# A new order of work between two expert loops, dummy products on TensorE and a drain on GpSimd

## The diff under test

GpSimd gets a drain between its last row scatter and the second expert loop. TensorE gets a helper that multiplies ones by ones (512 columns wide, result unused, into a bank that nothing reads any more), called at four places behind the last convolution: 4, 2, 6 and 32 products. The order of work changes on TensorE, ScalarE and VectorE. What is computed stays the same.

```diff
 # GpSimd
             for k in range(UNITS):
                 scatter_rows(k)
+            pool.drain()
             mixture(1)
 # TensorE
+            def keep_busy(n):
+                for _ in range(n):
+                    pe.matmul(bank[4][:, :], ones[:, :], ones[:, None, :].to_broadcast([P, 4, P]), start=True, stop=True)
...
-            convolve(0, 3, (0,))
             for g in (0, 1):
                 logits(1, 0, g)
-            convolve(0, 3, (1, 2))
+            convolve(0, 3)
...
             convolve(1, 0, (2,))
+            turn_half("CT", 1, "conv", 2)
             for g in (2, 3):
                 logits(1, 0, g)
-            turn_half("CT", 1, "conv", 2)
             convolve(1, 1, (0,))
...
             turn_tokens(1, 1, 1)
+            logits(1, 1, 0)
             convolve(1, 2, (2,))
-            for g in (0, 1):
-                logits(1, 1, g)
+            logits(1, 1, 1)
             convolve(1, 3, (0,))
...
             turn_back(1, 3)
+            keep_busy(4)
             rank(3)
             turn_tokens(1, 1, 3)
+            keep_busy(2)
             logits(1, 1, 3)
+            keep_busy(6)
             rank(4)
+            keep_busy(32)
             mixture(1)
 # ScalarE
             normalise_rows(0, (1,))
-            turned_tokens(1, 0, (2, 3))
+            turned_tokens(1, 0, (2,))
             prepare(1, 2)
+            turned_tokens(1, 0, (3,))
             root(*row_norm(1))
 # VectorE
             prepare(1, 2)
+            place_unit(0)
             row_scales(1)
-            place_unit(0)
             pad(1, 2)
             choose_unit(1)
+            add_choices(1, 3)
+            variances("conv3", 1, 1e-6)
             weigh_unit(1)
-            prepare(1, 3)
+            scales("conv3", 1)
+            apply("conv3", 1)
...
             choose_unit(3)
+            add_convolved(1, 3)
             place_unit(3)
+            convolved_statistics(1, 3)
+            variances(*row_norm(4), 1e-5)
             weigh_unit(3)
-            convolved(1, 3)
-            row_scales(4)
+            scales(*row_norm(4))
             choose_unit(4)
```

## What the kernel has to compute

```python
x = x + conv3x3_grouped(_ln_c(x), kernel, bias)    # 16 images of 16x16, 128 channels, 8 groups, SAME
t = _to_tokens(x)                                  # 4096 tokens of 128
h = _ln_t(t)
logits = h @ Ws + bs                               # 8 experts
probs = softmax(logits); route = argmax(probs)
y = gelu(h @ W1[route] + b1[route]) @ W2[route] + b2[route]
t = t + y * max(probs)
```

## Where the time went without the edit

| what | value |
|---|---|
| time, median of 3 runs (lowest to highest) | 514.98 us (513.77 to 516.63) |
| profiled execution, its own time / its span | 517.0 us / 515.0 us |
| busy share of the span: PE, PEld, DVE, ACT, POOL | 79%, 70%, 55%, 56%, 45% |
| first expert loop ends on PE | about 280 us |
| GpSimd's last fetch | 361.93 us |
| second expert loop on PE | 425.00 to about 503.2 us |
| PE busy in 372 to 402 us | nearly all of it |
| PE busy in 405 to 415 / 415 to 425 us | 3.29 / about 0 us |
| PE's granted clock at 405 to 406 / 407 to 408 / 414 to 425 / 431 to 432 us | 1.00 / 0.50 / 0.50 / 1.00 |

### Profiler output for the unedited kernel

How to read it: one execution, slowest core, us unless ns; L and a number is a source line. 1 busy time by engine, 2 the same in 40 slices (tenths; PEclk the granted TensorE clock), 3 DMA queues, 4 the chain that set the end, 5 groups by cost and what they waited for, 6 DMA issues and landing times. The chain is left out here.

```text
span 515.0 us, 11081 instructions
## 1 busy us (share of the span) xinstructions
PE 408.1 (79%) x2851; PEld 359.6 (70%) x2851; DVE 284.1 (55%) x1041; ACT 289.9 (56%) x728; POOL 233.4 (45%) x250
## 2 busy tenths in 40 slices
PE   2999999547699999999997017987889509999990
PEld 2566769546599999899997015665667408999990
DVE  6968446888244444444444244737674543667660
ACT  4584655853366666666664022135356717888880
POOL 2006400055445454444542777777365732455551
PEclk9999899755599999999999557988889757999996
DMA  7910000020122222322222112221672253333310
GB/s 196 311 58 0 0 1 2 1 124 41 33 65 66 67 67 62 72 62 66 67 64 55 51 52 53 55 52 52 196 240 74 103 155 106 106 103 101 101 43 0
DMA packets 44800, 40.20 MB, mean 78 GB/s; under 512 B 7637, under 2 KB 39642, under 8 KB 44512
## 3 DMA queue, kind: packets, MB, share of 16 engines
q1 hardware_dynamic: 37088, 24.05, 15.9%
q0 software_dynamic: 7104, 15.26, 11.2%
q10 hardware_dynamic: 576, 0.53, 0.4%
HBM read 25.51 MB, written 14.75 MB: 78 GB/s over the span
## 5 line engine op out<-in xcount | busy, mean ns | idle before, releaser
L834 PE MATMUL bank<-xgT,hidden 128*128 128x128 f32 x880 | 119.9, 281 | 0.3 <-ACT hidden L1116 0.2
L841 PE MATMUL bank<-ws,hidden 128*128 128x128 f32 x880 | 118.1, 278 | 0.5 <-issue 0.5
L834 PEld LDWEIGHTS bank<-xgT,hidden 128*128 128x128 f32 x880 | 110.5, 197 | 0.8 <-issue 0.8
L841 PEld LDWEIGHTS bank<-ws,hidden 128*128 128x128 f32 x880 | 107.8, 193 | 1.4 <-issue 0.6
L621 POOL DMA_INDIRECT xg<-rows,src x71 | 68.7, 968 | 76.3 <-PE bank L825 48.5
L582 POOL DMA_INDIRECT xd<-by_slot,pos_i x64 | 61.4, 959 | 28.7 <-issue 19.2
L1593 DVE TENSOR_SCALAR y<-bank,wt 128x128 f32<-128x128 f32 x71 | 24.9, 351 | 81.2 <-PE bank L841 80.1
L1105 ACT ACTIVATE hidden<-bank 128x512 f32<-128x512 f32 x71 | 42.4, 597 | 44.2 <-PE bank L834 44.2
L628 POOL DMA_INDIRECT result<-xd,to x39 | 38.4, 983 | 47.3 <-DVE to L1603 30.6
L1100 ACT ACTIVATE hidden<-bank,b_cols 128x128 f32<-128x128 f32 x156 | 44.6, 368 | 12.6 <-PE bank L834 12.6
L1576 DVE COPY ws<-w 128x512 f32 x110 | 49.8, 452 | 0.6 <-issue 0.6
(11 more groups left out here) (200 smaller groups left out, 729.9 us busy)
## 6 DMA issues: line engine op xcount, KB each, us to landing
w<-in_L_ffn_W SPq DMA_DIRECT2D x16, 512.0 KB, 6.1
ws<-sorted_rows SPq DMA_DIRECT2D x39, 129.0 KB, 2.1
by_slot<-y SPq DMA_DIRECT2D x71, 64.0 KB
rows<-xd SPq DMA_DIRECT2D x2, 1040.0 KB, 5.0
X<-in_x SPq DMA_DIRECT2D x8, 256.0 KB, 5.7
xg<-rows,src POOLq DMA_INDIRECT x71, 2.6
xd<-by_slot,pos_i POOLq DMA_INDIRECT x64, 2.5
sorted_rows<-void SPq DMA_DIRECT2D x5, 129.0 KB, 3.4
```

The source lines that it names most:

```text
L834: ins = pe.matmul(to_, w1_tile[t.r][:, k * P:(k + 1) * P], xgT[t.r][:, :], start=True, stop=True)
L841: ins = pe.matmul(p_y[t.r][:, 0:P], hT[t.r][:, k * P:(k + 1) * P], w2_tile[t.r][:, k, :], start=(k == 0), stop=(k == FC - 1))
```

## Forecast, written ahead of the run

The prediction took the chain ending in GpSimd's last row scatters, which the last expert loop waits for, to set the end. Order 3.0 and dummies 1.1: 515.0 - 3.0 - 1.1 = 510.9 us, range 507.3 to 514.0.

## On the chip

New time over old: 0.977, so faster.

The changed kernel takes 504.27 us (median; 503.48 to 504.3) against 515.47 us before: 11.2 us less, a ratio of 0.977 with a 95% interval of 0.9748 to 0.9793. The forecast, 510.9 us with a range of 507.3 to 514.0, had the direction, but its gain of 4.1 us is little more than a third of the measured one.

A forecast was written before the change was run, and what follows sets the result against it.

The forecast's parts named there:

- The drain: GpSimd, between last row scatter and second expert loop: it waits for work that must end anyway, costing 0 to 0.3 us.
- The order: Second half's gathers to the last expert loop: earlier padded convolution input (about 1.4 us) and earlier last logits, together about 3 us.
- The end of the routing: Before the last scatters: addition ahead of a placement gains about 0.8 us; eight logits take about 0.95 instead of 1.87 us.
- splitting the logits of one unit: Logits of unit 2, before the last scatters: splitting them keeps GpSimd's queue from taking back the about 3 us.
- The dummy products: TensorE before the last expert loop: holding the full clock into it is an even chance, 1.1 us in the mean.
- gain of 2.2 us for a full clock: Last expert loop, at half clock from 425.00 to 430.4 us: full clock from its start would give about 2.2 us.
- the forecast's bound of 9.1 us: Ahead of the last expert loop: the 32 dummy products take at most 9.1 us, ending near 418.7.
- The way to the other side: Half-clock dummies, 18 us in all, delay the last expert loop about 5 us, giving 517 us; chance of slower 0.08.

## Looking back

### Why the forecast had the direction and missed the size

The measured 11.2 us has two main causes of about equal size in the profiles: the drain took 6.0 us off the end of the program, and the new order let the second expert loop start 5.8 us earlier (0.8 us of it was given back inside the loop). By the medians of runs the drain put alone into the kernel before gave 4.2 us (3.0 to 7.6 by its interval), and the change without its drain 7.5 us (4.0 to 10.4). The dummy products gave nothing that can be seen.

**The drain, put down at 0 to 0.3 us: the step that failed most.** The forecast looked only at what a drain could cost where it stands and left the end of the program as it was. The gain is some 87 us later, at that end. The kernel before ran on for 9.5 us behind GpSimd's last scatter, the changed one for 3.5 us. The drain alone, in the kernel before, took the tail to 3.4 us and 4.2 us off the median (ratio 0.9898, 0.9854 to 0.9942); the change without it has a tail of 9.4 us. Moved ahead of the row scatters, so that 71 indirect DMAs follow it, the drain left a tail of 6.1 us; moved behind the first loop's gathers, with 135 behind it, 9.4 us, as without a drain. A picture that fits is that GpSimd owes time for indirect DMAs it has issued, and pays at the next drain or, without one, at the end of the program, when nothing else runs. Whether the debt goes by their number, their kind or the time since the drain is open. With the drain between the fetches and the scatters GpSimd stood about 5.6 us longer in place. Behind the scatters it waits 13 to 14 us for the first expert tile's result anyway, and a stop there is hidden. The trace before did show the 10.5 us between the start of the last scatter and the end of the span.

What is paid off is not seen in the records. In the Trainium skill, DMA: Bandwidth & Descriptors, section SWDGE vs HWDGE vs iDMA, GpSimd writes the descriptors of its DMAs to rings which the DMA engines then empty. A drain that has to settle those rings would fit such a debt, but no run here shows the rings, so this stays argued.

**The order, put down at 3 us: right in kind, too small.** The forecast said that the convolution of the second half's second block, (1,1), would start 1.4 us earlier, since ScalarE would reach its square root in time and the logits would stand behind the transposes. ScalarE did: VectorE's wait for it fell from 2.78 to 0.27 us. The convolution started 4.2 us earlier in the changed kernel's profile, and 6.9 us earlier in that of the change without the drain. The largest part missed is the first edit in the diff of TensorE's order, the logits ahead of convolution (0,3), which the forecast did not price. In the kernel before TensorE ran out of work at 352.5 us, stood until 355.6 us, and its granted clock was 0.50 from 355.6 to 362.4 us; a convolution's first product (nine matmuls) then took 3.95 us. With the logits first, and nothing else edited, the clock stayed at 1.00 from 350 to 365 us, the product took 2.57 us, the loop started 4.5 us earlier and the kernel took 514.67 instead of 517.67 us (ratio 0.9923, 0.9888 to 0.9958). The trace before had shown the fall in the middle of the convolutions (a mean clock of 0.66 from 355 to 365 us); the forecast priced the clock only behind them.

The other edits of order came on top. From the kernel with that one edit to the change without the drain the loop's start moves by another 3.8 us, and 3.0 us of it are there when the next convolution, (1,2), begins: the padded input comes earlier, and the product in front of it runs in 2.6 instead of 3.9 us, at the full clock.

**The end of the routing, put down at 0.8 + 0.92 = 1.7 of those 3 us: half of it, since GpSimd's queue took the rest back.** The transposes did come earlier, and their wait for VectorE fell from 2.02 to 0.41 us. The eight last logits took 1.53 us in the changed kernel's profile, not 0.95, since the clock fell to 0.50 at 401.2 us in the midst of them, in spite of the dummies ahead; in the profile of the change without the drain it held, and they took 1.06 us. But sixteen scatters, one per 1.29 us, leave GpSimd hardly a gap, so only 0.8 us of the 3.8 us above arise there. The forecast said that splitting the logits of one unit would keep that queue from taking the gain back. With the dummy products left out, the last logits took 1.88 instead of 1.06 us, and the last scatter came 126.8 us behind the first fetch instead of 127.2: no later.

**The dummy products, put down at 1.1 us in the mean of an even chance: no gain seen.** Without all 44 the kernel took 503.53 us, ratio 0.9733 (0.9665 to 0.9802), which holds the changed kernel's 0.977. That interval is 7 us wide; it is the profiles that show no gain. From its start to GpSimd's last result scatter the loop took 79.0 to 79.5 us in the four kernels without dummies and 79.4 to 80.5 us in the four with them. The step that failed is the idle stretch that the clock had to outlast. The forecast let the dummies end 3.3 us ahead of the loop (418.7 against 422). They ended 4.2 us ahead in the changed kernel's profile and 5.6 to 6.7 us ahead in the three others. In all four the clock fell 4.1 to 4.8 us behind the last dummy: in three of them while TensorE still stood idle, so that the loop began at 0.50, and in the changed kernel's 0.6 us into the loop. There it stayed at 0.50 until 425.0 us, 7.4 us into the loop, against 5.2 us without dummies, so a full clock at the first transpose bought nothing. The forecast's gain of 2.2 us for a full clock was itself read a little short, since the loop of the kernel before ran at 0.50 until 430.7 us and not 430.4.

The 32 products took 8.6 us, under the forecast's bound of 9.1 us. In the Trainium skill, TensorE: Matmul & The Clock Gate, section Wait — 56ns, not 53.3ns?, back-to-back products 512 wide start every 426.7 ns at the low and 215.7 ns at the high clock. The trace agrees: 0.43 us from one dummy to the next at 0.50, and 4.85 us for the weight loads of 23 of them at 1.00, 0.21 us each.

**The way to the other side**, dummies that run at the half clock, reach into the loop and delay it by 5 us, did not come about: they ended at 413.5 us, 4.2 us ahead of it. Its price was also too high: it doubled the convolution's 0.287 us to 0.57 us for each dummy, where those that did run at 0.50 took 0.43 us, or about 14 us for 32.

What stays open: the changed kernel's profile starts its loop 2.5 us later than those of the change without the drain or without the dummies. Its clock was at 0.50 from 340 to 350 us, where theirs was at 1.00, and the first product of convolution (0,3) took 4.19 instead of 2.57 us. Of the six kernels profiled with the logits first, two had this, though TensorE's program there is the same in all six. The two loops started 136.5 and 137.5 us behind the first fetch; with all edits of order and the clock at 1.00 there it was 133.8 to 134.2 us. So part of the order's gain, 5.8 us in one profile and 8.3 us in another, seems to depend on how the clock falls in a run; what makes it fall was not found.

### What to carry to other kernels

Look behind the last instruction: where GpSimd has issued many indirect DMAs, compare the end of its last one with the end of the span, and try a drain in a place where GpSimd has to wait anyway and where few of its DMAs follow. When edits of order are priced, read the granted clock of each stretch first; an idle of 3.1 us in the middle of matrix work was followed by 6.8 us at the half clock, and filling it let the loop start 4.5 us earlier. Dummy products are worth trying only where real work follows at once (a stretch of 4.2 us was too long here), and not where another engine's queue sets the end.

### What the hardware showed that was not expected

- The end of the program takes 9.4 to 9.5 us behind GpSimd's last indirect DMA with 135 or 206 of them since the last drain, 6.1 us with 71 and 3.4 to 3.5 us with 39. A drain in the middle took 5.6 us of GpSimd's time behind 135.
- The granted clock fell 4.1 to 4.8 us behind the last of 32 dummy products in four profiles: in three with TensorE still idle, in one 0.6 us after it had taken up work again.
- The same instructions of TensorE had the clock at 0.50 or at 1.00 for up to 10 us in different kernels' profiles. In the new order the two loops behind a low clock started 2.3 to 3.7 us later than the three behind a high one. In the old order it cost nothing: the first product of convolution (0,3) took 3.82 us in the kernel before and 2.58 us in that with the drain alone, and the loop started 142.3 and 142.4 us behind the first fetch.
